# One pause less in the weight fetches, zero products while the cross attention fills, and the experts' norm batch by batch

**Profile.** How to read it: one execution, slowest core, us unless ns; L and a number is a source line. 1 busy time by engine, 2 the same in 40 slices (tenths; PEclk the granted TensorE clock), 3 DMA queues, 4 the chain that set the end, 5 groups by cost and what they waited for, 6 DMA issues and landing times.

```text
span 390.8 us, 7983 instructions; the slowest of 8 cores (387.4 to 390.8 us)
## 1 busy us (share of the span) xinstructions
PE 350.0 (90%) x2788; PEld 280.9 (72%) x2788; DVE 274.7 (70%) x850; ACT 249.4 (64%) x557; POOL 149.7 (38%) x199
## 2 busy tenths in 40 slices
PE   8999899999997568799999978775989879999996
PEld 3688588888863358688888866353766648888885
DVE  5867588999975756799999999654545546434444
ACT  1767275656457759989999983185767737653231
POOL 4353222414123254666566554274344431310000
PEclk9999999999999869999999999999899999999999
DMA  5999989999999795988888962749998956998000
GB/s 95 157 160 160 161 123 146 150 151 153 137 138 134 98 139 70 124 104 112 120 97 116 126 95 25 112 39 147 160 158 122 145 71 106 145 151 112 0 2 27
DMA packets 20807, 44.80 MB, mean 115 GB/s; under 512 B 4240, under 2 KB 5280, under 8 KB 20768
## 3 DMA queue, kind: packets, MB, share of 16 engines
q0 software_dynamic: 17280, 43.00, 79.4%
q1 hardware_dynamic: 3344, 1.04, 1.2%
q10 hardware_dynamic: 144, 0.26, 0.3%
HBM read 87.02 MB, written 0.26 MB: 223 GB/s over the span
## 4 chain that ended last, share of the span: by engine, by line
PE 38%; DVE 21%; issue 19%; POOL 13%; ACT 4%; DMA 3%; POOLq 0%; DVEq 0%; ACTq 0%
PE ps L703 15%; PE ps L740 6%; POOL ca_rstd L1313 5%; DVE ca_nq L1572 4%; DMA w_upper<-in_e_w 3%; PE ps L493 3%; POOL w_upper L194 3%; DVE ca_stats L1546 3%; POOL w_lower L217 3%; PE ps L1380 2%; DVE ca_y L1611 2%; PE ps L481 2%; PE ps L1439 2%; PE ps L104 2%; PE ps L1404 2%
## 5 line engine op out<-in xcount | busy, mean ns | idle before, releaser
L703 PE MATMUL ps<-m_XT,w_upper 128*128 128x256 bf16 x512 | 85.5, 273 | 0.5 <-DVE m_XT L794 0.5
L208 ACT ACTIVATE w_lower<-w_upper 128x1536 bf16<-128x1536 bf16 (+2 forms) x53 | 71.6, 1356 | 8.6 <-DMA w_upper<-in_e_w 8.5
L703 PE MATMUL ps<-m_XT,w_lower 128*128 128x256 bf16 x256 | 69.8, 273 | 0.0
L703 PEld LDWEIGHTS ps<-m_XT,w_upper 128*128 128x128 bf16 x512 | 49.9, 98 | 6.9 <-DVE m_XT L794 1.1
L740 PE MATMUL ps<-w_upper,m_hT 128*128 128x256 bf16 x256 | 43.6, 273 | 0.8 <-DVE x L889 0.6
L1380 PE MATMUL ps<-w_upper,ct_xs 128*128 128x256 bf16 (+1 forms) x256 | 37.0, 260 | 6.4 <-DVE ct_xs L1160 4.0
L663 ACT ACTIVATE m_hT<-m_hid 128x512 bf16<-128x512 f32 x32 | 20.1, 628 | 23.4 <-DVE m_hid L855 16.4
L740 PE MATMUL ps<-w_lower,m_hT 128*128 128x256 bf16 x128 | 34.9, 273 | 0.0
L217 POOL DMA_DIRECT2D w_lower<-in_b_w x16 | 14.0, 874 | 48.9 <-ACT w_lower L208 33.6
L1380 PEld LDWEIGHTS ps<-w_upper,ct_xs 128*128 128x128 bf16 x256 | 24.0, 103 | 10.4 <-issue 4.4
L868 DVE TENSOR_TENSOR m_hT<-m_hid,m_hT 128x512 bf16<-128x512 f32 x32 | 22.0, 688 | 12.7 <-ACT m_hT L663 12.7
(11 more groups left out here) (239 smaller groups left out, 912.5 us busy)
## 6 DMA issues: line engine op xcount, KB each, us to landing
w_upper<-in_b_w POOLq DMA_DIRECT2D x16, 384.0 KB, 11.0
w_lower<-in_b_w POOLq DMA_DIRECT2D x16, 384.0 KB, 10.9
w_upper<-in_e_w POOLq DMA_DIRECT2D x16, 384.0 KB, 10.8
w_lower<-in_e_w POOLq DMA_DIRECT2D x16, 384.0 KB, 10.9
w_upper<-in_c_w POOLq DMA_DIRECT2D x16, 320.0 KB, 8.0
w_lower<-in_c_w POOLq DMA_DIRECT2D x16, 320.0 KB, 6.0
w_upper<-in_d_w POOLq DMA_DIRECT2D x4, 384.0 KB, 7.9
w_lower<-in_d_w POOLq DMA_DIRECT2D x4, 384.0 KB, 8.0
```

The source lines that it names most:

```text
L208: act.activation(self.parts[1][:, s, cols], self.parts[0][:, s, cols], ACT.Copy, scale=-1.0).then_inc(self.negated, 1)
L703: mm = pe.matmul(GU[:, 2 * (u % 2) + half, blocks(f)], w.part(a, FIRST + u, at, at + P), XT[:, b, ch, :], start=(ch == 0 and (a, b) == PRO ...
```

**Old kernel.**

| What | Value |
|---|---|
| time, three runs | 394.88, 394.85, 411.47 us (median 394.88) |
| profiled execution, its own time | 392.58 us |
| its span on the slowest core | 390.8 us |
| TensorE (PE) busy | 350.0 us, 90% |
| VectorE (DVE) busy | 274.7 us, 70% |
| ScalarE (ACT) busy | 249.4 us, 64% |
| GpSimd (POOL) busy | 149.7 us, 38% |
| DMA | 44.80 MB, mean 115 GB/s |

**Task.**

```python
x = x + gamma * attention(layernorm(x), ctx, ctx)        # 8 heads over the channels of each batch
x = x + experts_clipped(layernorm(x))                    # 16 experts, top 4, hidden 256
x = x + cross_attention_fp8(layernorm(x), ctx)           # 8 groups x 2 heads: self part and context part, fp8 rounding
x = x + decoder_layer(layernorm(x))                      # causal attention (4 groups), then 8 experts, top 2, hidden 512
```

**Modification.** Four things. `PAUSES` has two steps in place of three, so from "c" on every planned chunk number is one higher. Zero products are added: 6 after the context heads, 5 ahead of the first projection, 8 between the first step's two projections, 4 after the second step's, 3 after the first turn of q and k. Batch 0 is normalised for the experts "b" ahead of batch 1's division and update in "a", and only then batch 1. In the tokens of "c", batch 1 of the first two kinds is scaled on VectorE, and batch 0 on ScalarE as soon as it is turned; one negation moves to VectorE after the norm.

```diff
--- before.py
+++ after.py
@@ -144,21 +144,22 @@
     RING = 4
     LEAD = 4
     BEFORE = 6
-
-    PAUSES = (2, 7, 12)
+    AMONG = 23
+
+    PAUSES = (5, 11)
 
     LOADS = {
-        "c": {u: [27 + u] for u in range(16)},
+        "c": {**{u: [28 + u] for u in range(8)}, **{u: [27 + u] for u in range(9, 16)}},
         "d": {-1: [43, 44], 0: [45, 46], 1: [47], 2: [48, 49], 3: [50], 4: [51], 5: [52], 6: [53], 7: [54]},
         "e": {-1: [55, 56], 0: [57], 1: [58], 2: [59]},
     }
     LOWERS = {
-        "c": {u: [23 + u] for u in range(16)},
+        "c": {**{u: [24 + u] for u in range(12)}, 13: [36], 14: [37], 15: [38]},
         "d": {-1: [39, 40], 0: [41, 42], 1: [43], 2: [44, 45], 3: [46], 4: [47], 5: [48], 6: [49], 7: [50]},
         "e": {-1: [51, 52], **{u: [53 + u] for u in range(7)}},
     }
     NEGATES = {
-        "c": {0: [24], 1: [25, 26], **{u: [25 + u] for u in range(2, 16)}},
+        "c": {**{u: [25 + u] for u in range(11)}, 11: [36], 12: [37], 13: [38], 14: [39], 15: [40]},
         "d": {0: [41, 42], 1: [43, 44], 2: [45], 3: [46, 47], 4: [48], 5: [49], 6: [50], 7: [51]},
         "e": {-1: [52], **{u: [53 + u] for u in range(7)}},
     }
@@ -195,6 +196,8 @@
 
     def negate_on_vector(self, dve, n):
         s, cols = self.cols(n)
+        if n == self.AMONG:
+            dve.wait_ge(self.negated, n)
         dve.wait_ge(self.upper_in[n % self.RING], 16 * (n // self.RING + 1))
         dve.tensor_scalar(self.parts[1][:, s, cols], self.parts[0][:, s, cols], -1.0, None,
                           ALU.mult).then_inc(self.negated, 1)
@@ -202,7 +205,7 @@
     def negate(self, act, n):
 
         s, cols = self.cols(n)
-        if n == self.BEFORE + 1:
+        if n in (self.BEFORE + 1, self.AMONG + 1):
             act.wait_ge(self.negated, n)
         act.wait_ge(self.upper_in[n % self.RING], 16 * (n // self.RING + 1))
         act.activation(self.parts[1][:, s, cols], self.parts[0][:, s, cols], ACT.Copy,
@@ -400,8 +403,17 @@
         ticks(STEPS, [(0, pairs), (0, minimum), (0, others), (0, negate)])
         w.negate_on_vector(dve, w.BEFORE)
         k.cross.make(dve)
-        divided(1)
-        update(1)
+
+    def last_batch(dve):
+        dve.wait_ge(pv_ok, STEPS)
+        b = B - 1
+        dve.reciprocal(rsum[:, b, :, None], weighed(b)[:, :, DQ:VC]).then_inc(recip_ok, 1)
+        dve.wait_ge(recip_ok, b + 1)
+        dve.tensor_tensor(att[:, b].rearrange("p c (h d) -> p (c h) d", d=DQ), weighed(b)[:, :, 0:DQ],
+                          rsum[:, b, :, None].to_broadcast([P, DC * H, DQ]), ALU.mult).then_inc(att_ok, 1)
+        dve.wait_ge(att_turned, b + 1)
+        dve.scalar_tensor_tensor(out=x[:, b, :], in0=R[:, b, 0:D], scalar=gamma[:, 0:1], in1=x[:, b, :],
+                                 op0=ALU.mult, op1=ALU.add).then_inc(x_ok, 1)
 
     @block.scalar
     def _(act):
@@ -510,7 +522,7 @@
               [(turn, 1), (turn, 0), (weighted, 2), (weighted, 1), (weighted, 0)])
         k.keep_clock(pe, 3)
         turn_out(1)
-    return x_ok, B
+    return (x_ok, B), last_batch
 
 
 
@@ -538,7 +550,8 @@
         self.hT = sb("hT", [P, 2, 2, 2, T], BF16)
 
 
-def moe(k: Kernel, w: Weights, m: Moe, buf: MoeBuffers, scope, src, src_ok, out=None, beside=None):
+def moe(k: Kernel, w: Weights, m: Moe, buf: MoeBuffers, scope, src, src_ok, out=None, beside=None,
+        last_batch=None):
 
 
 
@@ -748,7 +761,8 @@
     @block.vector
     def _(dve):
         dve.wait_ge(k.small_in, k.SMALL)
-        dve.wait_ge(*src_ok)
+        if not last_batch:
+            dve.wait_ge(*src_ok)
         if rms:
             dve.wait_ge(consts, 1)
         count = [0]
@@ -773,12 +787,20 @@
             dve.wait_ge(rstd_ok, g + 1)
             dve.tensor_scalar(norm[:, g, :], src[:, g, :], mv[:, g, 0:1], rstd[:, g:g + 1],
                               ALU.subtract, ALU.mult).then_inc(norm_ok, 1)
-        for g in range(B):
-            moments(g)
-        if m.clipped:
+        if last_batch:
+            dve.wait_ge(src_ok[0], 1)
+            moments(0)
+            normed(0)
+            last_batch(dve)
+            dve.wait_ge(*src_ok)
+            moments(1)
             dve.tensor_scalar(up_bias[:], bias[:, :, 1, :], 1.0, None, ALU.add).then_inc(share_ok, 1)
-        for g in range(B):
-            normed(g)
+            normed(1)
+        else:
+            for g in range(B):
+                moments(g)
+            for g in range(B):
+                normed(g)
 
 
         dve.wait_ge(turned, B)
@@ -963,9 +985,13 @@
         def _(pe):
             for f in range(5, self.FILLS):
                 self.fill(pe, f)
+            self.k.keep_clock(pe, 6)
 
     def fetch(self, pool, i):
         self.w.fetch(pool, self.FIRST + i + self.w.BEFORE - len(self.w.PAUSES))
+
+    def negate_on_vector(self, dve, i):
+        self.w.negate_on_vector(dve, self.FIRST + i + self.w.BEFORE + 1 - len(self.w.PAUSES))
 
     def negate(self, act, i):
         self.w.negate(act, self.FIRST + i + self.w.BEFORE + 1 - len(self.w.PAUSES))
@@ -1027,6 +1053,8 @@
         dve.wait_ge(rstd_ok, 1)
         for g in range(B):
             norm(dve, 0, g, second).then_inc(norm_ok, 1)
+        if heads:
+            heads.negate_on_vector(dve, 2)
 
     def first_norm(dve):
         dve.wait_ge(rstd_ok, 2)
@@ -1115,7 +1143,7 @@
                   for b, dt in ((buf.gate, BF16), (buf.hid, F16)))
         xq = sb("xq", [P, KINDS, DC, T], BF16)
         scale, norm = k.cross.scale, k.cross.norm
-        made, chain, rounded, xs_hi, self.xs_lo = k.sems("ct", "made chain rounded xs_hi xs_lo")
+        made, made_dve, chain, rounded, xs_hi, self.xs_lo = k.sems("ct", "made made_dve chain rounded xs_hi xs_lo")
         heads.after_moe()
         TP, turned, _ = double_norm(k, w, "c", None, buf.norm, scope, src_ok, heads)
         heads.after_norm()
@@ -1123,9 +1151,14 @@
         @block.scalar
         def _(act):
             act.wait_ge(k.cross.ok, 1)
-            act.wait_ge(turned, B)
-            for v in range(KINDS):
-
+            act.wait_ge(turned, 1)
+            for v in range(N):
+                for c in range(DC):
+                    ins = act.activation(y[:, v, c, 0:P], TP[:, 0, c * P:(c + 1) * P], ACT.Identity,
+                                         bias=norm[:, 1, v, c:c + 1], scale=norm[:, 0, v, c:c + 1])
+                ins.then_inc(made, 1)
+            act.wait_ge(made_dve, 1)
+            for v in range(N, KINDS):
                 for c in range(DC):
                     ins = act.activation(y[:, v, c, :].rearrange("p (g t) -> p g t", g=B),
                                          TP[:, :, c * P:(c + 1) * P], ACT.Identity, bias=norm[:, 1, v, c:c + 1],
@@ -1135,16 +1168,22 @@
                 heads.evacuate(act, f)
             for v in range(KINDS):
                 if v == N:
-                    heads.negate(act, 2)
+                    heads.negate(act, 3)
                 act.wait_ge(rounded, v // N + 1)
                 for c in range(DC):
                     ins = act.activation(self.xs[:, 0, v, c, :], xq[:, v, c, :], ACT.Copy, scale=scale[:, v, c:c + 1])
                 ins.then_inc(xs_hi, 1)
-            heads.negate(act, 3)
 
         @block.vector
         def _(dve):
             STEPS = len(ROUND_FP8)
+            dve.wait_ge(turned, B)
+            for v in range(N):
+                for c in range(DC):
+                    ins = dve.tensor_scalar(y[:, v, c, P:T], TP[:, 1, c * P:(c + 1) * P], norm[:, 0, v, c:c + 1],
+                                            norm[:, 1, v, c:c + 1], ALU.mult, ALU.add)
+            ins.then_inc(made_dve, 1)
+            dve.wait_ge(made_dve, 1)
 
             def rounds(n, steps):
 
@@ -1278,6 +1317,7 @@
         rot_ok, nq_ok = (rot_q, rot_k), (nq_dve, nq_pool)
         o_free = cat_ok
     CONSTS = 3
+    WARM = {(0, 0): 8, (1, 1): 4}
     EARLY = 0 if cross else 1
     group, batch = lambda u: u // B, lambda u: u % B
 
@@ -1339,6 +1379,7 @@
         COLS = 6 * P
         if cross:
             zeroed.then_inc(w.used, heads.CHUNKS)
+            k.keep_clock(pe, 5, 5)
             RUNS = ([(0, 2, 0), (2, 4, 1)], [(0, 1, 2), (1, 2, 3)])
         else:
             RUNS = ([(0, 4, None)], [(0, 2, None)])
@@ -1381,6 +1422,8 @@
                                            start=(ch == 0 and (wpart, xpart) == PRODUCTS[0]),
                                            stop=(ch == DC - 1 and (wpart, xpart) == PRODUCTS[-1]))
                 mm.then_inc(proj_ok[bank], 1)
+                if cross and (u, bank) in WARM:
+                    k.keep_clock(pe, WARM[u, bank], 5)
             return f
 
         def turn_qk(u):
@@ -1392,6 +1435,8 @@
             for h in range(NH):
                 mm = pe.transpose(TQ[:, h // 4, h % 4 * P:(h % 4 + 1) * P], nq[:, u % 2, h, :], ident[:])
             mm.then_inc(tq_ok, 1)
+            if cross and u == 0:
+                k.keep_clock(pe, 3, 5)
 
         def scores(u):
             pe.wait_ge(qk_ok, u + 1)
@@ -1662,10 +1707,10 @@
```

(4 more changed lines are left out.)

**Estimate beforehand.** VectorE and ScalarE were taken to carry the cross-attention fill, with TensorE partly idle at a low clock. Terms 0.7 + 0.4 + 2.15 + 1.4 = 4.65 us, taken as 4.3 off 394.88, gave 390.6 us, range 387.2 to 394.0.

**After the run.** Change in run time: -0.57%.

The changed kernel takes 0.9943 of the time of the kernel before, with a 95% interval of 0.9918 to 0.9969, from 20 runs of each. Of the 394.88 us before that is 2.25 us less, with 1.2 to 3.2 as the interval: under 2%, but the whole interval lies on the faster side. The plain medians of the 20 runs are 395.5 us before and 405.04 us after, but both sets contain runs in which one die was slower at a lower clock, and the ratio leaves these out.

The account below looks back on a forecast made before the run.

Parts of the forecast that it names:

- a wait for weights: Ahead of the third step's projections in the cross-attention fill: a 2.15 us wait for chunks 22 and 23 should vanish.
- a low TensorE clock: Third step's projections: if zero products hold the clock, 4.01 us at 0.65 become 2.6 us, 1.4 us less.
- Batch 0's norm ahead of batch 1's: At the experts' entry: with batch 0 done earlier, about 0.7 us goes between batch 1's statistics and its normalisation.
- The shared scaling copies: Eight scaling copies take 3.77 us on ScalarE; shared with VectorE, the first four end about 0.4 us sooner.
- One pause less: Around the attention fill: it mostly fills 4.4 us of idle transfer time, so the third step's 2.15 us wait vanishes.
- The strongest way to the other side: Experts: denser fetches fill the DMA queue, ScalarE waits for a chunk to negate, gates come late; ends at 397 us.

**Why the prediction was wrong.**

It forecast 4.3 us less, 390.6 us. Measured are 2.25 us less (ratio 0.9943, 0.9918 to 0.9969). The direction was right; the gain is about half, and two steps of the sum failed.

**Main cause of the outcome.** The change shortens the filling of the cross attention, but by less than was summed up: the median core needs 2.97 us less from the first matmul of the experts to the fifth root of the attention (108.45 in place of 111.42; a root is the instruction `ca_rstd` on GpSimd, one per step). The forecast had the two largest terms, a wait for weights and a low TensorE clock in the third step, at 3.55 us; they were worth 1.87, as VectorE's own chain takes over. The entry to the experts then gives part of the gain back: in the profiled executions the first expert matmul moved from 49.02 to 49.55 us on the median core, and from 50.02 to 52.51 on the slowest. With only the negation of chunk 6 (the sign change on VectorE that waits for that chunk of weights to land) taken out of its way, the latest entry was 49.82 us, and the kernel took 0.9914 (0.9889 to 0.9939) of the time before, 3.4 us less. By the times alone this last step is likely, not certain.

**The wait for weights and the clock were added, 2.15 + 1.4 = 3.55 us.** This step failed in size, and is the largest error. TensorE did get the time back. Before, it waited 2.15 us for chunk 23 (landed at 142.7, projections from 142.80), and the projections took 4.01 us; after, it didn't wait, and they took 2.14. The forecast had even this term too small, as it took the clock of 0.65 from a window of 5 us that begins ahead of the projections; during them it was 0.50, the 1.2 GHz level. Counted from the first root, the third step's projections ended at 10.1 us before and at 6.6 after, 3.5 us sooner, but the third root came only 1.83 us sooner (10.05 us after the first in place of 11.88). Behind TensorE stood VectorE's own chain. Before the change, VectorE finished the normalisation of the second step (`ca_nq`) at 144.72 and began the third step's statistics at 146.19 (timeline):

```profile
144.38 0.34 DVE L1572 TENSOR_SCALAR ca_nq<-x_kv,ca_mv,ca_rstd 128x128 f32<-128x128 f32 x1
146.19 0.87 DVE L1546 BATCH_NORM_STATS2 ca_stats<-ca_qs 128x6 f32<-128x128 f32 x4 [1.46 <-ACT ca_qs L1476]
```

After it there is no gap between them:

```profile
143.21 0.34 DVE L1617 TENSOR_SCALAR ca_nq<-x_kv,ca_mv,ca_rstd 128x128 f32<-128x128 f32 x1
143.46 0.86 DVE L1591 BATCH_NORM_STATS2 ca_stats<-ca_qs 128x6 f32<-128x128 f32 x4
```

Only VectorE's lost time was there to be won. From the start of the last `ca_nq` to these statistics it is 1.81 us before and 0.25 after, 1.56 less, and from there to the variance 0.29 less (148.32 - 146.19 against 145.30 - 143.46). That makes 1.85 at this step on core 5. On the median core it was 1.15, and with the 0.72 of the next two steps 1.87 us. Without any zero products the clock was at 0.50 to 0.63 during these projections on four cores of eight, and the stretch from the first to the third root stayed within 0.2 us of the floor of 10.03; with three pauses and the negations of before, but zero products, it stayed within 0.4 us. So two cures on top of each other win no more than one.

**Batch 0's norm ahead of batch 1's was to save 0.7 us.** The size was right, though the statistics at 43.71 us that it was read from are batch 0's and not batch 1's (both batches' stood behind batch 1's update). From batch 1's multiplication on VectorE to the first expert matmul it is 5.91 us on the best core after and 6.71 on the slowest before, 0.8 less, both at the full clock. It shows in the start where chunk 6 is early: 48.16 us on the best core, against 48.86 before. The step overlooked what stands ahead of that norm in VectorE's order, a wait for a transfer. Core 7 stood there for 3.32 us, then did batch 0's norm, and TensorE's clock fell to the 1.2 GHz level meanwhile, so that ten zero products ahead of the real work, which stood there in both kernels, took 4.47 us; with the negation of chunk 6 behind the norms they took 2.32 on a core at the full clock. With the entry's order put back as it was, the kernel took 0.995 (0.993 to 0.9971) of the time before: in time the new order gained nothing. The Trainium skill, TensorE: Matmul & The Clock Gate, section "Wait — 56ns, not 53.3ns?", has 426.7 ns from start to start for 512 columns at the low clock and 215.7 at the full one, 211 apart. The trace agrees within 4 ns: (4.47 - 2.32) / 10 is 215 ns.

**The shared scaling copies were to save 0.4 us.** From the first expert matmul to the first rounding it is 0.63 us less on the median core, of which 0.12 are given back up to the first projection. The size was right; no run took the shared scaling out alone, but with each other part of the change taken back the stretch to the first rounding stayed at 74.51 to 74.52 us on the median core.

**One pause less was to end the wait.** Its transfers did fill the idle time (a share of 1.07 and 1.08 in place of 0.74 and 0.66), but it wasn't needed for most of the gain: with the three pauses back and all else as changed, the third step didn't wait for weights either, and the kernel took 0.9933 (0.9909 to 0.9957) of the time before. To the fifth root the median core took 0.7 us more (109.15 in place of 108.45), which may be chance. What the forecast left out is the negations: where they stood, on ScalarE, they held up the second transfers. GpSimd waited 7.77 us for one before it issued that of chunk 22 (kernel before):

```profile
130.31 0.87 POOL L217 DMA_DIRECT2D w_lower<-in_c_w  x1 [7.77 <-ACT w_lower L208]
```

With the negations moved it went out at 122.72 us in place of 130.56 on another core, even with three pauses, and at 131.78 when they were put back.

**What wasn't priced.** One negation of 1.25 us on ScalarE no longer stands ahead of the first copy of q out of TensorE's result: 6.97 us in place of 7.56 from the first projection to the first root, and 7.60 when only the two moved negations were put back. That stretch is 0.6 us shorter.

Put together from the medians: 0.63 - 0.12 + 0.59 + 1.87 = 2.97 us in the fill, 0.16 given back in the steady steps, and 0.53 at the entry. That leaves 2.3, close to the measured 2.25; but it comes from one execution of each kernel, and the interval of 1.2 to 3.2 is wider than most of these terms, so the closeness is in part luck.

**The strongest way to the other side** was 397 us by late gates in the experts, as denser fetches keep ScalarE waiting. From the first expert matmul to the first rounding of the cross attention's tokens all eight cores took 74.50 to 74.52 us (75.13 before), so it didn't happen. The late transfer struck VectorE, before the experts.

Three things stay open. With the negations and pauses of before, but zero products, chunk 23's transfer landed a median of 6.9 us after its issue, against 7.75 us in the kernel before; why isn't known, and it flatters the zero products a little. How far the zero products hold the clock isn't settled either: during the third step's projections it was full on five cores of eight in the changed kernel, and on four without them. And the 1.1 us between the changed kernel and the one with the negation moved lie in overlapping intervals; the trace's entries carry the case more than the times do.

**What to carry to other kernels.**

Two delays on one path are not added before the slack behind them is known: look at the engine that takes over, and its idle time there is about the most that can be won (1.85 us here, of 3.5 that TensorE gained). And read a clock over the instructions that it is to price, not over a window beside them. Before work is put ahead of a critical instruction on an engine that keeps its order, look at what already stands there. A wait for a transfer that was harmless with idle time behind it (0.6 to 3.4 us over the cores before) becomes the critical path once that time is filled. And a median core isn't the time: the slowest of eight is, so a step that gains 0.7 us on some cores and starts another 2.5 later is no gain.

**What the runs showed of the hardware.**

Zero products meant to hold TensorE's clock can cost time where the clock has already fallen. Ten of them took 2.32 us at the full level and 4.47 at 0.50 of it, and the last 1.5 us of these held up operands that were already there. The clock also fell without the change having touched the place: from the norm before the last experts to the end, cores took either about 71.4 or about 73.0 us, in both kernels (one core of eight before, four after). On core 7 of the changed kernel the granted clock was 0.66 at 323 to 328 us (columns: stretch, its us, busy us of TensorE, its weight loads, VectorE, ScalarE and GpSimd, granted clock, share of the DMA engines, GB/s):

```profile
318.00:323.00 5.00, 4.32 (x24) 2.24 (x23) 3.80 (x13) 1.51 (x4) 2.72 (x7) 1.00 0.70 77
323.00:328.00 5.00, 4.77 (x28) 3.38 (x28) 3.11 (x17) 1.70 (x3) 0.00 (x0) 0.66 0.82 159
```

In the kernel with chunk 6 negated late no core had it, in the one with the zero products left out two had it, and with three pauses and the two negations back four had it. No edit sorts these, so it is read as chance; that wasn't tested. It adds 1.6 us to a core, which is as much as most parts of this change are worth.
